# Third lists packed by own block of 256 rows, one 256-wide sum per listed tile

## The diff under test

The third-level lists are packed by the quarter of the own rows (256) in which the column's maximum lies. Every quarter has two tiles, so a list has 8 tiles for 7. `hot` and its matmul cover 256 rows for 1,024. Places come from four counts, one for each quarter. One tile more per list is gathered and compared, and the buffers of the tiles are laid out anew.

```diff
-    TT = 7
+    KEYS, WITHIN = 4, 2
+    TT = KEYS * WITHIN
+    SPAN = OWN // KEYS
     ND = NP * TT
     NL = ND + 1
-    BATCHES = [(0, 4), (4, 7), (7, 14)]
+    BATCHES = [(0, 4), (4, 8), (8, 16)]
...
-    DEEP_BY_VECTOR = {3, 6, 10, 13}
+    DEEP_BY_VECTOR = {3, 7, 11, 14}
...
-        own_r, rest_r = R.take([OWN + F]), [None, R.take([REST1])]
-        deep_at = [R.at + n * DEEP for n in range(4)]
-        hot_tied = arena_t[:, R.at + 4 * DEEP:R.at + 4 * DEEP + OWN]
+        own_r = R.take([OWN + F])
+        IN_OWN_RING = 6
+        deep_at = [R.at + n * DEEP for n in range(IN_OWN_RING)]
+        rest_r = [arena_t[:, R.at:R.at + REST0], arena_t[:, R.at + 3 * DEEP:R.at + 3 * DEEP + REST1]]
+        assert REST0 <= 3 * DEEP and REST1 <= 3 * DEEP
+        hot_tied = arena_t[:, R.at + IN_OWN_RING * DEEP:R.at + IN_OWN_RING * DEEP + OWN]
         narrow_at = both + RA * CHUNK * OWN // 2
-        assert R.at + 4 * DEEP + OWN <= narrow_at
+        assert R.at + IN_OWN_RING * DEEP + OWN <= narrow_at
...
-        hot = [d[:, 0:OWN] for d in deep] + [hot_tied]
-        narrow_before = math.ceil((DEEP_OVER * WIDE // 2 + 3 * DEEP) / (WIDE // 2)) + RN
+        hot = [d[:, 0:SPAN] for d in deep] + [hot_tied]
+        narrow_before = math.ceil((DEEP_OVER * WIDE // 2 + OVER * DEEP) / (WIDE // 2)) + RN
...
+        key_ranks = rank_ps[:, 0:KEYS * KT].rearrange("p (k t) -> p k t", k=KEYS)
...
-                        if n == 4:
+                        if n == IN_OWN_RING:
...
+                pool.wait_ge(q_used, IN_OWN_RING)
...
+                    if stage == "second":
+                        pe.matmul(key_ranks.rearrange("p k t -> p (k t)"), ones_b, counts.rearrange("p k t -> p (k t)"),
+                                  start=True, stop=True)
+                        pe.matmul(key_ranks[:, :, 0:tiles], below_b, keyed[:, :, 1:tiles + 1], start=False, stop=True,
+                                  skip_group_check=True).then_inc(k_rank, 1)
...
+                    at = key_of(n) * SPAN
+                    pe.matmul(agg_ps[at // 512][:, at % 512:at % 512 + SPAN], h_of[n], hot[n],
+                              start=(n < TT and at % 512 == 0 and n % WITHIN == 0), stop=(n >= TT),
+                              skip_group_check=True).then_inc(q_used, 1)
+                def sum_tied():
                     for u in range(2):
-                        mm = pe.matmul(agg_ps[u][:, :], h_of[n], hot[n][:, u * 512:(u + 1) * 512],
-                                       start=(n == 0), stop=(n == NL - 1))
+                        mm = pe.matmul(agg_ps[u][:, :], h_of[ND], hot[ND][:, u * 512:(u + 1) * 512],
+                                       start=False, stop=True, skip_group_check=True)
...
+                def keys_of(l):
+                    t = PAIR * ST
+                    pay = pay_s[:, pair_of(l), :]
+                    step(dve.tensor_scalar(key_i, pay[:, :, 4], -1.0, float(WEIGHED + SUB - 1), ALU.mult, ALU.add))
+                    after_steps()
+                    step(dve.tensor_scalar(key_i, key_i, 1, None, ALU.logical_shift_right))
+                    after_steps()
+                    step(dve.tensor_tensor(of_key, key_i.unsqueeze(1).to_broadcast([P, KEYS, t]),
+                                           key_k.unsqueeze(2).to_broadcast([P, KEYS, t]), ALU.is_equal))
+                def scan_keyed(l):
+                    after_steps()
+                    step(dve.tensor_tensor(keyed[:, :, 1:KT], of_key,
+                                           kept_of("second", l).unsqueeze(1).to_broadcast([P, KEYS, KT - 1]), ALU.mult))
+                    after_steps()
+                    dve.tensor_tensor_scan(counts.rearrange("p k t -> p (k t)"), restart.rearrange("p k t -> p (k t)"),
+                                           keyed.rearrange("p k t -> p (k t)"), 0.0, ALU.mult, ALU.add).then_inc(k_mask, 1)
+                def places_keyed(l):
+                    dve.wait_ge(k_rank, number("second", l) + 1)
+                    step(dve.tensor_tensor(placed, key_ranks[:, :, 0:KT - 1].rearrange("p k t -> p t k"),
+                                           keyed[:, :, 1:KT].rearrange("p k t -> p t k"), ALU.mult))
+                    at = BAD_KEYS + l * KEYS
+                    step(dve.tensor_tensor(bad[:, at:at + KEYS], key_ranks[:, :, KT - 1], most, ALU.is_gt))
+                    after_steps()
+                    step(dve.tensor_reduce(place_s, placed, AX.X, ALU.add))
...
+                        places_keyed(g)
+                        step(dve.scalar_tensor_tensor(rank_i[:, 0:tiles], lost_now, DROPPED, place_s, ALU.mult, ALU.add))
...
+                        at = key_of(n) * SPAN
+                        ins = dve.tensor_scalar(hot[n], iota_own[:, at:at + SPAN], winner[:, n:n + 1], win[:, n:n + 1], ALU.is_equal, ALU.mult)
...
+                keys_of(0)
                 judge_second(0)
                 judge_second(1)
-                scan_kept("second", 0)
+                scan_keyed(0)
...
-                deep_max(6)
+                deep_max(7)
```

More of the change, by code:

```diff
@@ L164, in build_program @@
     with ExitStack() as ctx:
-        arena_t = ctx.enter_context(nc.sbuf_tensor("arena", [P, 52200], F32))
+        arena_t = ctx.enter_context(nc.sbuf_tensor("arena", [P, 53000], F32))
         flag = ctx.enter_context(nc.sbuf_tensor("flag", [1, 1], I32))
@@ L213, in build_program @@
         tied_s = A.take([NG * ST])
+        KT = PAIR * ST + 1
+        key_i = A.take([PAIR * ST], U32)
+        key_k = A.take([KEYS])
+        keyed, restart, counts = A.take([KEYS, KT], BF16), A.take([KEYS, KT], BF16), A.take([KEYS, KT], BF16)
+        of_key = A.take([KEYS, PAIR * ST], BF16)
+        placed, place_s = A.take([PAIR * ST, KEYS]), A.take([PAIR * ST])
+        most = A.take([KEYS])
         rank_i = A.take([GT], U32)
@@ L247, in build_program @@
         LISTS = NG + NG + NP + 1
-        bad = A.take([LISTS + 3])
-        BAD_SPREAD, BAD_OWN, BAD_LAST = LISTS, LISTS + 1, LISTS + 2
+        bad = A.take([LISTS + 3 + NP * KEYS])
+        BAD_SPREAD, BAD_OWN, BAD_LAST, BAD_KEYS = LISTS, LISTS + 1, LISTS + 2, LISTS + 3
         outside = A.take([NT])
@@ L261, in build_program @@
         R = Arena(arena_t, both)
-        own_r, rest_r = R.take([OWN + F]), [None, R.take([REST1])]
-        deep_at = [R.at + n * DEEP for n in range(4)]
-        hot_tied = arena_t[:, R.at + 4 * DEEP:R.at + 4 * DEEP + OWN]
+        own_r = R.take([OWN + F])
[4 more added lines that the diff above has]
+        hot_tied = arena_t[:, R.at + IN_OWN_RING * DEEP:R.at + IN_OWN_RING * DEEP + OWN]
         narrow_at = both + RA * CHUNK * OWN // 2
-        assert R.at + 4 * DEEP + OWN <= narrow_at
+        assert R.at + IN_OWN_RING * DEEP + OWN <= narrow_at
         DEEP_OVER = 12
-        deep_at += [narrow_at + DEEP_OVER * WIDE // 2 + n * DEEP for n in range(3)]
-        rest_at = deep_at[-1] + DEEP
+        OVER = TT - IN_OWN_RING
+        deep_at += [narrow_at + DEEP_OVER * WIDE // 2 + n * DEEP for n in range(OVER)]
+        assert deep_at[-1] + DEEP <= ring_end
         deep_at += [narrow_at + n * DEEP for n in range(TT)]
-        assert deep_at[-1] + DEEP <= deep_at[4] and rest_at + REST0 <= ring_end and len(deep_at) == ND
-        rest_r[0] = arena_t[:, rest_at:rest_at + REST0]
+        assert deep_at[-1] + DEEP <= deep_at[IN_OWN_RING] and len(deep_at) == ND
         deep = [arena_t[:, at:at + DEEP] for at in deep_at]
@@ L279, in build_program @@
         h_of = [x_rows[:, n, :] for n in range(ND)] + [own_r[:, OWN:OWN + F]]
-        hot = [d[:, 0:OWN] for d in deep] + [hot_tied]
-        narrow_before = math.ceil((DEEP_OVER * WIDE // 2 + 3 * DEEP) / (WIDE // 2)) + RN
+        hot = [d[:, 0:SPAN] for d in deep] + [hot_tied]
+        narrow_before = math.ceil((DEEP_OVER * WIDE // 2 + OVER * DEEP) / (WIDE // 2)) + RN
         MB = 4
         agg, out_sb = A.take([OWN]), A.take([OT, O])
-        E = Arena(arena_t, R.at + 4 * DEEP + OWN)
+        E = Arena(arena_t, R.at + IN_OWN_RING * DEEP + OWN)
         sum_sb = [E.take([O]) for _ in range(MB)]
@@ L377, in listed_tile, with key_of @@
             return what, g * SIZE[what] + k - STARTS[what, g]
+        def key_of(n):
+            return n % TT // WITHIN
         def summed_by_pool(n):
@@ L415, in _ @@
                     pool.memset(p, -0.5)
+                pool.memset(restart[:, :, 1:KT], 1.0)
+                pool.memset(restart[:, :, 0:1], 0.0)
+                for k in range(KEYS):
+                    pool.memset(keyed[:, k, 0:1], float(WITHIN * k))
+                    pool.memset(most[:, k:k + 1], float(WITHIN * P * (k + 1)))
                 pool.memset(idx_none, N).then_inc(c_ones, 1)
@@ L430, in _ @@
                 pool.iota(iota_own, [[1, OWN]], int(COUNTED) + WEIGHED * P, 0, allow_small_or_imprecise_dtypes=True)
+                pool.iota(key_k, [[1, KEYS]], 0, 0, allow_small_or_imprecise_dtypes=True)
                 pool.iota(weight, [[-1, SUB]], WEIGHED + SUB - 1, 0, allow_small_or_imprecise_dtypes=True)
```

(35 more changed lines are left out.)

## The computation

```python
h = jnp.maximum(_layernorm(x, axis=-1), 0.0)
proj = jnp.einsum('nf,hfo->hno', h, W)
scores = jax.nn.leaky_relu(s_src[:, :, None] + s_tgt[:, None, :], negative_slope=0.2)
attn = jax.nn.softmax(adj[None, :, :] + scores, axis=1)
vals = jnp.einsum('hij,hjo->hio', attn, proj)
out = x + jax.nn.elu(vals + h[None, :, :]).mean(axis=0)
```

## The kernel as it stood

| what | value |
|---|---|
| time, median of three | 275.43 us |
| profiled execution: span, first to last instruction, of the slowest core | 271.3 us (all cores 268.7 to 271.3) |
| time beside that span (the profiled execution's own was not kept, so the median) | 275.43 us, 4.1 us above the span |
| busy PE, DVE, ACT, POOL | 22%, 63%, 65%, 41% |
| index of the tied list written (DVE L825) | 227.2 us |
| sums copied from PSUM (ACT L659, DVE L1077) | from 252.7 us |
| granted TensorE clock, 186.0-206.6, 206.6-221.3, 221.3-235.3 us | 0.79, 0.84, 0.63 |
| granted TensorE clock, 235.3-251.0, 251.0-271.3 us | 0.89, 0.87 |
| distance of two f32 weight loads of L538: at 208 us, at 213 us | 0.85, 0.43 us |
| one third-level gather and its block gather on POOL, start to start | 2.6 us |
| one compare of a 3,072-wide tile on ACT (L619) | 2.94 us |
| one `hot` tile of 1,024 rows on DVE (L952), in the batch of seven | 0.72 us |

### Profiler output for the unedited kernel

The page is one execution under the profiler, slowest core; times in us unless marked ns, Lnnn a source line. Parts: engine busy times, 40 slices in busy tenths (PEclk is TensorE's granted clock), DMA queues, the critical chain, the costliest instruction groups (busy, mean ns, idle before and its releaser), DMA issues.

```text
span 271.2 us, 1487 instructions; the slowest of 8 cores (268.7 to 271.3 us)
## 1 busy us (share of the span) xinstructions
PE 59.6 (22%) x251; PEld 27.5 (10%) x251; DVE 169.7 (63%) x515; ACT 176.1 (65%) x178; POOL 109.9 (41%) x139
## 2 busy tenths in 40 slices
PE   0500010100000010010010000002803970199980
PEld 0100000000000000010000000001201430044330
DVE  0457999930009999974469610618999939584393
ACT  3999000445399999799999499999488400404550
POOL 8100028256000515885604788722886003400171
PEclk9999999999999999999999999999965896589996
DMA  6999999999992463999950699970897000350002
GB/s 152 286 279 273 324 326 332 333 343 328 325 311 103 109 215 85 269 338 280 293 212 0 232 322 304 325 281 14 270 295 265 1 0 0 124 213 0 0 24 64
DMA packets 15780, 55.92 MB, mean 206 GB/s; under 512 B 3083, under 2 KB 5643, under 8 KB 13580
## 3 DMA queue, kind: packets, MB, share of 16 engines
q0 software_dynamic: 10656, 37.63, 43.2%
q1 hardware_dynamic: 3392, 17.30, 19.9%
q10 hardware_dynamic: 1716, 0.82, 1.2%
HBM read 62.10 MB, written 0.52 MB: 231 GB/s over the span
## 4 chain that ended last, share of the span: by engine, by line
DMA 25%; DVE 22%; ACT 20%; PE 13%; issue 10%; POOL 8%; SPq 0%; DVEq 0%; POOLq 0%
ACT arena L611 18%; DMA arena<-first_upper,arena 14%; PE bank L538 11%; POOL arena L443 8%; DMA arena<-own_upper 7%; DMA arena<-second_upper,arena 4%; DVE arena L952 4%; DVE arena L778 2%; DVE arena L1088 2%; DVE arena L689 1%; DVE arena L858 1%; ACT arena L625 1%; DVE arena L1101 1%; DVE arena L691 1%; PE bank L555 1%
## 5 line engine op out<-in xcount | busy, mean ns | idle before, releaser
L611 ACT ACTIVATE arena<-arena 128x2048 bf16<-128x2048 bf16 x49 | 102.0, 2083 | 13.1 <-DMA arena<-first_upper,arena 13.0
L443 POOL DMA_INDIRECT arena<-first_upper,arena x32 | 34.4, 1074 | 54.7 <-DVE arena L808 47.1
L538 PE MATMUL bank<-arena 128*128 128x512 f32 x60 | 30.2, 663 | 22.5 <-DVE arena L952 11.9
L443 POOL DMA_INDIRECT arena<-second_upper,arena x20 | 21.5, 1075 | 28.6 <-ACT arena L611 23.9
L619 ACT ACTIVATE arena<-arena 128x3072 bf16<-128x3072 bf16 x10 | 29.3, 2936 | 4.8 <-DMA arena<-third_upper,arena 4.8
L689 DVE TENSOR_TENSOR arena<-arena 128x2048 bf16<-128x2048 bf16 x16 | 19.6, 1226 | 14.8 <-DMA arena<-own_upper 14.8
L526 PE MATMUL bank<-arena 128*128 128x17 bf16 (+3 forms) x11 | 2.1, 192 | 121.8 <-DVE arena L699 95.2
L625 ACT ACTIVATE arena<-arena 128x128 f32<-128x128 f32 x23 | 9.3, 480 | 24.5 <-DVE arena L874 24.5
L481 POOL TENSOR_TENSOR arena<-arena 128x7 f32<-128x7 f32 (+2 forms) x4 | 6.1, 1516 | 36.8 <-DVE arena L870 36.7
L443 POOL DMA_INDIRECT arena<-third_upper,arena x14 | 15.6, 1118 | 12.2 <-DVE arena L806 8.9
L778 DVE TENSOR_TENSOR arena<-arena 128x2048 bf16<-128x2048 uint32 (+3 forms) x11 | 19.1, 1739 | 0.0
(11 more groups left out here) (166 smaller groups left out, 205.7 us busy)
## 6 DMA issues: line engine op xcount, KB each, us to landing
arena<-own_upper SPq DMA_DIRECT2D x16, 1024.0 KB, 20.4
arena<-x ACTq DMA_DIRECT2D x1, 512.0 KB
arena<-first_upper,arena POOLq DMA_INDIRECT x32, 8.3
out<-arena SPq DMA_DIRECT2D x4, 128.0 KB, 2.3
arena<-second_upper,arena POOLq DMA_INDIRECT x20, 7.8
arena<-W ACTq DMA_DIRECT2D x1, 256.0 KB, 23.8
arena<-blocks_x,arena POOLq DMA_INDIRECT x15, 6.5
arena<-third_upper,arena POOLq DMA_INDIRECT x14
```

The costliest lines, as they stand in the source:

```text
L443: pool.indirect_dma_start(to, None, rows, bass.IndirectOffsetOnAxis(index, 0), bounds_check=last, oob_is_err=False).then_inc(landed, 16)
L538: mm = pe.matmul(agg_ps[u][:, :], h_of[n], hot[n][:, u * 512:(u + 1) * 512], start=(n == 0), stop=(n == NL - 1))
L611: act.activation(ring_n[k % RN], ring_n[k % RN], ACT.Sigmoid, bias=start[:, n:n + 1], scale=scale[:, n:n + 1].bitcast(F32), accum_out=reac ...
```

## Timing with the edit

The edit cost 2.4% of the run time.

The changed kernel takes 282.67 us, the median of four runs (280.82 to 283.87); the kernel before takes 276.26 us over the runs beside it. The ratio is 1.0237, interval 1.0203 to 1.0271: slower, by about 6.5 us. The forecast was 278.2 us in a range of 273.0 to 281.0.

The account below looks back on a forecast made before the run. The tied list's chain was taken to bound the kernel: ranks 0.6 us later, wider placing +0.6, TensorE wait -0.4 (+0.8), tied matmul +1.5, first projections +0.5; sum +2.8 us, 278.2 us, range 273.0 to 281.0.

Parts of the forecast that it names:

- shorter sums gain at most the 4.7 us that VectorE waited for TensorE at the placing: Tied list's ranks: only the chain's start can move, at most 4.7 us, and the extra tile takes that back.
- The masks of the last batch: Last batch before the output tiles: its masks fall from 5.1 to about 1.8 us.
- GpSimd would issue the last block gather at 212: Second list: four tiles lie behind the power op, which waits for VectorE to about 200.9; gather at 212, 205.79 before.
- this gather lands 3 us after its issue, at 215: Last block gather: lands at 215; block and deep maxima take 5 us, VectorE ready near 221.5 instead of 216.6.
- keyed placing costs 0.8 us on the way to the list: Ahead of GpSimd's power op: about 0.8 us of keyed placing, besides one more tile to locate.
- the low clock costs 2.0 us in all: After TensorE idles about 8 us: tied matmul at the slow cadence +1.5 us, first projections +0.5 us.
- the kernel would come out at 272 us if the last gathers landed before anyone asked for them: Other side: 4.7 us come off less 1 us of placing, clock costs nothing; faster by over 1% given 0.15.

Follow-up runs that it names:

- plain placing: Changed kernel with the third lists placed by one count as before, eighth tile and short sums kept: 277.78 us against 276.21, ratio 1.0061.

## Looking back

### Why the prediction was wrong

The way was right and the size was not: it forecast 278.2 us (2.8 us slower) and the kernel took 282.67, about 6.5 us slower than the 276.26 of the kernel before.

The main cause of the outcome is the second third-level list. The change makes it eight tiles, the last of them far from empty, and everything up to the tied list waits for that one. Median over the cores, the list's index came 1.2 us later after the last second-level judgement, the last block gather was issued 5.9 us later after the index, and VectorE began the block maxima 1.0 us later after that gather. With the short sums alone (256-row masks and one matmul per tile, nothing else changed) the kernel took 272.46 us, 3.7 us less than before. With the eighth tile added, but the columns placed by one count as before, it took 277.78 us; with the keyed placing (places from four counts) as well, 282.67 us. So the short sums gain 3.7 us, the tile costs 5.3 and the keyed placing 4.9.

Point by point:

- That shorter sums gain at most the 4.7 us that VectorE waited for TensorE at the placing, as the chain of the tied list waits for neither the last batch nor its masks: right from the tied list's index to its mask, which takes 21.6 us (21.4 before), whatever the sums take. It is wrong behind the mask. In the kernel before the tied sum followed TensorE's last work without a pause on all eight cores, with its mask ready 2.4 us earlier (median; 0.4 us on the slowest core, from which the prediction was read). The short sums removed that wait too, and the low clock took most of it back. And the 4.7 us were those of the slowest core; the median gain at the placing was 3.3 us (4.8 to 1.5). The masks of the last batch, forecast at about 1.8 us, took 2.67 us, and nothing waited for them.
- That GpSimd would issue the last block gather at 212, as it waits for VectorE ahead of its power op with four tiles behind it: right within about 1 us. Counted from the last second-level judgement it came after 33.0 us (median), and the forecast was 32.1. With the power op moved two tiles later the kernel took 278.80 us, by the ratios to the kernel before 3.4 us less.
- That this gather lands 3 us after its issue, at 215: this is the step that failed. VectorE began the block maxima 5.9 us after the gather's start (median), 2.9 us later than assumed. In the kernel before the same gather landed after 3.1 us on the slowest core, but after 4.0 us in the median of the eight (3.0 to 5.4); in the changed kernel it was 5.5 us (4.5 to 6.5) on the five cores whose landing was recorded. It hangs on how full the last tile is. With plain placing, which leaves the eighth tile nearly empty, the block maxima began after 2.6 us; with keyed placing and the last tile emptied after 4.1 us, and the kernel took 278.53 us.
- That keyed placing costs 0.8 us on the way to the list: 1.0 us by its operations (6.8 us for 5.8 on most cores), and on some cores more. On two or three of the eight cores in each profiled execution with it (the one with the last tile emptied aside), VectorE stood 0.9 to 2.7 us between two neighbouring small operations of this stretch, up to three times. What these gaps are was not tried, and the slowest core of the changed kernel's profiled execution had none.
- That the low clock costs 2.0 us in all (1.5 in the tied sum, 0.5 in the first projections): the mechanism right, the size too small. The tied sum took 3.78 us for 1.88, the stretches behind it grew by 1.6 us, and with TensorE kept busy ahead of the tied sum the kernel took 279.02 us, by the ratios 3.2 us less.
- That the kernel would come out at 272 us if the last gathers landed before anyone asked for them: it was the other way round; on the slowest core VectorE stood over 2 us for each of the last three blocks.

The size is 3.7 us above the forecast one (6.5 for 2.8); the rest of the 4.5 us between 278.2 and 282.67 is that the kernel before took 276.26 us in the four runs and the forecast started from 275.43. In medians over the cores the misses are 1 us on the way to the last gather, 2.9 us at its landing, 1 us that was not there to be gained at the placing and 1.1 us behind the copied sums, and the other way 1.9 us between the mask and the copied sums, where 1.5 us more were forecast and 0.4 us fewer were measured. Together that is about 4 us. That the wait behind the mask, which the prediction did not see, made up for other misses is luck. With both the power op moved and TensorE kept busy the change takes 274.05 us against 274.54, no difference that can be told.

### What to carry to other kernels

Shortening an engine's work is worth only the waits that end on it: read those (4.7 us at the placing on the slowest core here, 3.3 us of it to be gained in the median) before the engine's busy time (14.7 and 14.0 us). Read them on every core: the wait behind the tied mask was 0.4 us on the slowest core and 2.4 us in the median. An instruction without idle time ahead of it was not waiting for its operand. Before a tile is added to a list, follow the last tile and not the count: who issues it, what stands in that issuing queue ahead of it (a power op that waits for another engine cost 3.4 us here), and how full it is. And where work is taken from TensorE ahead of a chain's end, count the low clock of what comes after the new idle time (3.2 us here), or fill that time with work that changes nothing.

### What the runs showed of the hardware

- The clock: after 9.13 us without work TensorE's four instructions of 512 columns took 3.78 us at a weight-load distance of 0.85 us, and 1.99 us when it had worked up to 0.49 us before. In the windows of these instructions the granted clock was 0.50 and 1.00:

```profile
core 2: us, PE busy (x) PEld busy (x) DVE busy (x) ACT busy (x) POOL busy (x), PEclk, DMA share, GB/s
256.80:258.80 2.00, 1.97 (x4) 0.66 (x4) 0.00 (x0) 0.00 (x0) 0.00 (x0) 1.00 0.00 0
259.40:261.40 2.00, 1.95 (x6) 0.94 (x7) 0.19 (x2) 1.97 (x2) 0.00 (x0) 1.00 0.00 0
```

  The Trainium skill (TensorE: Matmul & The Clock Gate, Part 1: The HAM clock gate) names two levels, 1.2 and 2.4 GHz; the trace agrees, 0.50 and 1.00 of full speed.
- An f32 matmul at half the width took half the time at the same clock: the weight loads of neighbouring instructions start 0.43 us apart with 256 columns and 0.85 us with 512 at a granted clock of 0.50, and 0.21 and 0.43 us at 1.00. The batches came out at 0.36 us for an instruction of 256 columns (16 in 5.73 us) and 0.52 us for one of 512 (28 in 14.68 us), since the mean granted clock in the short batch was 0.64, against 0.83 in the long one.
- The landing of an indirect gather of 128 rows of 1 KB, issued right behind one of 128 rows of 6 KB: from the start of its issue 4.0 us in the kernel before (median), 5.5 us in the changed one, and 2.2 us with plain placing, on the cores whose landing was recorded. The bytes that still moved go the same way. From the start of the last block gather to the block maxima, on the slowest core before, on the slowest core after, and on one core with plain placing:

```profile
DMA packets 313, 0.39 MB, mean 79 GB/s; under 512 B 243, under 2 KB 243, under 8 KB 312
...
DMA packets 328, 1.18 MB, mean 213 GB/s; under 512 B 119, under 2 KB 119, under 8 KB 327
...
DMA packets 270, 0.35 MB, mean 100 GB/s; under 512 B 208, under 2 KB 208, under 8 KB 269
```

  The Trainium skill (DMA: Bandwidth & Descriptors, Anatomy of one DMA) puts the part that does not depend on the size at about 2.0 us; the trace agrees, 2.1 us on a core with plain placing on which 0.00 MB moved in that time.
- VectorE's gaps, from the timeline of one core with keyed placing (the run with the power op moved), at rows that stand 0.03 to 0.04 us apart on a quiet core:

```profile
185.00 0.20 DVE L759 TENSOR_REDUCE arena<-arena 128x10 f32<-128x40 f32 x1
...
186.29 0.17 DVE L837 SCALAR_TENSOR_TENSOR arena<-arena 128x10 uint32<-128x10 f32 x1 [1.09 <-DVE arena L759]
...
187.74 0.17 DVE L843 TENSOR_SCALAR arena<-arena 128x10 uint32<-128x10 uint32 x1 [1.27 <-issue]
187.82 0.17 DVE L844 TENSOR_SCALAR arena<-arena 128x10 uint32<-128x10 uint32 x1
...
189.22 0.24 DVE L846 TENSOR_TENSOR arena<-arena 128x80 f32<-128x80 uint32 x1 [1.23 <-DVE arena L844]
```

Here 1.09, 1.27 and 1.23 us of standing are put down to an operation that had long ended, or to nothing. In the kernel before and with the short sums alone the stretch from the last second-level judgement to the index list was 5.8 us on all eight cores. It was up to 8.6 us with the whole change and 10.5 us with the power op moved. GpSimd issues nothing during these gaps: its last gather ahead of them starts at 183.23 us and takes 1.01 us. The cause is open.
